# A graph network on one core: rows of 342 and 513 elements for the compares, gather indices two laps ahead

## The diff under test

The last unit's source numbers are stored as two rows of 513, the 513th a filler; `near` becomes 1026 long. In the layer rounds `away` is written and read as three rows of 342 at a pitch of 344, and `oh` written as two rows of 513 at a pitch of 514; matmuls still read 512 of each. In the last round both are used as two rows of 512, and `away` is made once more for it ahead of the round. SyncE loads `idx` two laps ahead, when the gathers of the lap's sixth unit have landed in G; before, it loaded one lap ahead when the lap's second unit came up.

```diff
+NEAR = 2 * (UE + 1)
+AWAY = NEAR // 3 + 2
...
-        near = sb("near", [P, 2 * UE], I32)
-        away = sb("away", [P, LAPS, 2 * UE], I16)
-        oh = sb("oh", [P, OH_SLOTS, 2 * UE], BF16)
+        near = sb("near", [P, NEAR], I32)
+        away = sb("away", [P, LAPS, 3 * AWAY], I16)
+        oh = sb("oh", [P, OH_SLOTS, 2, NEAR // 2 + 1], BF16)
...
+        def near_rows(late):
+            if late:
+                return near[:, :].rearrange("p (h e) -> p h e", h=2)[:, :, 0:UE]
+            return near[:, :].rearrange("p (r e) -> p r e", r=3)
+
+        def away_rows(q, late):
+            if late:
+                return away[:, q, 0:2 * UE].rearrange("p (h e) -> p h e", h=2)
+            return away[:, q, :].rearrange("p (r e) -> p r e", r=3)[:, :, 0:NEAR // 3]
+
+        def hot_rows(n, late):
+            return oh[:, n, :, 0:UE if late else NEAR // 2]
...
                         if j % LAP == 1:
                             sp.wait_ge(s_ready, freed(w, 2))
+                            sp.sem_inc(sp_turn, 1)
                             load_keep(i * LAPS + (q + 1), 1 - q)
-                            sp.wait_ge(b_ready, freed(w, 2))
-                            load_idx(i * LAPS + (q + 1), 1 - q)
                             sp.wait_ge(away_ready, (l * TURNS + i) * LAPS + (q + 1))
+                            sp.sem_inc(sp_turn, 1)
                             load_near(i * LAPS + (q + 1))
+                        if j % LAP == LAP - 2:
+                            sp.wait_ge(gathered[slot(j)], (l * TURNS + i) * 128 + 128)
+                            sp.sem_inc(sp_turn, 1)
+                            load_idx(i * LAPS + (q + 2), q)
                         sp.wait_ge(b_ready, freed(w, 2))
                         sp.dma_start(At[:, j % 2, :], attr_u[i * TURN + j]).then_inc(attr_ready[j % 2], 16)
...
             load_idx(0, 0)
+            load_idx(1, 1)
...
                     load_keep(i * LAPS + (q + 1), 1 - q, keep_next)
-                    sp.wait_ge(b_ready, done(v + LAYERS * UNITS))
-                    load_idx(i * LAPS + (q + 1), 1 - q)
-                    sp.wait_ge(away_ready, (i + LAYERS * TURNS) * LAPS + (q + 1))
+                    sp.wait_ge(away_ready, (i + LAYERS * TURNS) * LAPS + (q + 2))
+                    sp.sem_inc(sp_turn, 1)
                     load_near(i * LAPS + (q + 1))
+                    if not last:
+                        sp.wait_ge(gathered[slot(q * LAP + FETCHED - 1)], i * 128 + (LAYERS * TURNS * 128 + 128))
+                        sp.sem_inc(sp_turn, 1)
+                        load_idx(i * LAPS + (q + 2), q)
...
-                        ins = pe.matmul(psD[D * h:D * h + D, :], pieces[:, a, s, :], oh[:, n, h * UE:(h + 1) * UE],
+                        ins = pe.matmul(psD[D * h:D * h + D, :], pieces[:, a, s, :], oh[:, n, h, 0:UE],
                                         start=(a == 0 and s == 0), stop=False, skip_group_check=True)
...
-                ts(away[:, q, :], near[:, :], node_f[:, 0:1], None, ALU.subtract).then_inc(away_ready, 1)
+                ts(away_rows(q, late), near_rows(late), node_f[:, 0:1], None, ALU.subtract).then_inc(away_ready, 1)
...
-                ts(oh[:, oh_at(q, a), :], away[:, q, :], float(a), None, ALU.is_equal).then_inc(oh_ready, 1)
+                ts(hot_rows(oh_at(q, a), late), away_rows(q, late), float(a), None, ALU.is_equal).then_inc(oh_ready, 1)
...
+            spread(LAYERS * ALL_LAPS, 0, late=True)
+            dve.wait_ge(away_ready, LAYERS * ALL_LAPS + 2)
             for a in range(LAP, LATE[0]):
-                hot(LAYERS * TURNS, 0, a)
+                hot(LAYERS * TURNS, 0, a, late=True)
```

More of the change, by code:

```diff
@@ L60 @@
 PIECES = 3
+NEAR = 2 * (UE + 1)
+AWAY = NEAR // 3 + 2
+assert NEAR % 3 == 0 and NEAR // 2 % 2 == 1
 LATE = (10, 10, 10, 10, 9, 0, 0)
@@ L270, in build @@
         pool_turn = sem("pool_turn")
+        sp_turn = sem("sp_turn")
         pe_turn = sem("pe_turn")
@@ L335, in build @@
         keep_next = keep_d[:, 1:1 + HALF].rearrange("h (l e) -> h l e", e=PAD)
-        rows_l = src_rows.rearrange("(l e) -> l e", e=2 * UE)
+        rows_l = src_rows.rearrange("(l e) -> l e", e=NEAR)
         attr_u = attr.rearrange("c (u e) -> u c e", e=UE)
@@ L1052, in tiles, with spread, hot @@
                 return a[:, c0:c0 + n].unsqueeze(2).broadcast_to([P, n, D])
-            def spread(n, q):
+            def spread(n, q, late=False):
                 dve.wait_ge(near_loaded, n * 16 + 16)
-                ts(away[:, q, :], near[:, :], node_f[:, 0:1], None, ALU.subtract).then_inc(away_ready, 1)
-            def hot(t, q, a):
+                ts(away_rows(q, late), near_rows(late), node_f[:, 0:1], None, ALU.subtract).then_inc(away_ready, 1)
+            def hot(t, q, a, late=False):
                 n = (t * LAPS + q) * NT + a
                 if a == 0:
-                    dve.wait_ge(away_ready, t * LAPS + q + 1)
+                    dve.wait_ge(away_ready, t * LAPS + q + (2 if late else 1))
                 dve.wait_ge(oh_used, freed(n, OH_SLOTS))
-                ts(oh[:, oh_at(q, a), :], away[:, q, :], float(a), None, ALU.is_equal).then_inc(oh_ready, 1)
+                ts(hot_rows(oh_at(q, a), late), away_rows(q, late), float(a), None, ALU.is_equal).then_inc(oh_ready, 1)
             def split(value, ready, count, used, n):
@@ L1222, in late_hot @@
                 for a in late_steps(x):
-                    hot(i + LAYERS * TURNS, q, a)
+                    hot(i + LAYERS * TURNS, q, a, late=True)
             def turn(i, last=False):
@@ L1231, in turn @@
                     if j % LAP == 4 and not (last and j // LAP == LAPS - 1):
-                        spread((i + LAYERS * TURNS) * LAPS + (j // LAP + 1), 1 - j // LAP)
+                        spread((i + LAYERS * TURNS) * LAPS + (j // LAP + 1), 1 - j // LAP, late=True)
+            spread(LAYERS * ALL_LAPS, 0, late=True)
+            dve.wait_ge(away_ready, LAYERS * ALL_LAPS + 2)
             for a in range(LAP, LATE[0]):
-                hot(LAYERS * TURNS, 0, a)
+                hot(LAYERS * TURNS, 0, a, late=True)
             front(0, 0)
@@ L1286 @@
     laps = src.reshape(2, ALL_LAPS, LAP, P, K)[:, :, :FETCHED].transpose(1, 3, 2, 4, 0).reshape(ALL_LAPS, -1)
-    rows = src.reshape(2, ALL_LAPS, LAP, UE)[:, :, FETCHED].transpose(1, 0, 2).reshape(ALL_LAPS, -1)
+    rows = np.zeros((ALL_LAPS, 2, NEAR // 2), np.int32)
+    rows[:, :, :UE] = src.reshape(2, ALL_LAPS, LAP, UE)[:, :, FETCHED].transpose(1, 0, 2)
+    rows = rows.reshape(ALL_LAPS, -1)
     src_seam = src[HALF - 1:]
-    src, src_rows = (np.concatenate([a, a[:1]]).reshape(-1) for a in (laps, rows))
+    src, src_rows = (np.concatenate([a, a[:2]]).reshape(-1) for a in (laps, rows))
     dst = np.full((EP,), N, np.int32)
```

## The program it belongs to

```python
h = relu(layernorm(x))
for l in range(3):
    m = relu(concat([h[dst], h[src], edge_attr]) @ msg_w[l] + msg_b[l])
    agg = segment_sum(m, dst)
    h = relu(concat([h, agg]) @ upd_w[l] + upd_b[l])
x = x + h
h = relu(layernorm(x))
msg = relu(h[src]) + 1e-7                  # e = exp(msg*t - segment max), w = e / segment sum of e
out = segment_sum(msg * w, dst) + h
x = x + relu(out @ W1 + b1) @ W2 + b2
```

## Baseline

| what | value |
|---|---|
| median of three runs | 7868.54 us (7867.98 to 7870.46) |
| profiled execution, its span | 7867.73 us, 7865.9 us |
| TensorE busy (matmul) | 6519.8 us, 83% |
| GpSimd busy | 5753.0 us, 73% |
| VectorE busy | 5236.7 us, 67% |
| compares L1065 | 5488, mean 433 ns |
| gathers L531 | 5376, mean 992 ns |
| `away` L1057 | 112, 128x1024 int16 from int32 |
| mean granted TensorE clock | 0.877 of full |

### Profiler output for the unedited kernel

One profiled execution on the slowest core, in us unless ns is written; L12 is line 12 of the kernel. 1 busy time (PEld: TensorE's weight loads), 2 busy tenths in 40 slices (PEclk: granted clock), 3 DMA queues, 4 the chain that ended last, 5 costly groups with the idle time before them and its releaser, 6 DMA issues. The chain is left out here.

```text
span 7865.9 us, 145823 instructions
## 1 busy us (share of the span) xinstructions
PE 6519.8 (83%) x45919; PEld 3696.5 (47%) x45919; DVE 5236.7 (67%) x9173; ACT 1669.5 (21%) x2928; POOL 5753.0 (73%) x5779
## 2 busy tenths in 40 slices
PE   2699999999579999999949999999985777777777
PEld 1355555555345555555525555555543444444444
DVE  6466666666456666666636666666667888888886
ACT  0011111111111111111111111111113455555453
POOL 3777777777677777777767777777766777777774
PEclk9988999999789998899969999999887888888886
DMA  8344444444234444444414444444432444444442
GB/s 338 79 108 111 108 106 108 107 108 107 56 98 108 108 106 108 111 108 107 107 48 106 107 109 107 108 108 106 108 98 71 131 130 129 130 129 131 129 131 87
DMA packets 1180132, 884.39 MB, mean 112 GB/s; under 512 B 802627, under 2 KB 954886, under 8 KB 1179462
## 3 DMA queue, kind: packets, MB, share of 16 engines
q1 hardware_dynamic: 731414, 318.56, 16.2%
q10 hardware_dynamic: 262720, 361.38, 12.9%
q0 software_dynamic: 185456, 195.90, 11.8%
HBM read 500.86 MB, written 374.35 MB: 111 GB/s over the span
## 5 line engine op out<-in xcount | busy, mean ns | idle before, releaser
L531 POOL DMA_INDIRECT G<-table,idx x5376 | 5334.3, 992 | 1679.7 <-issue 1653.5
L803 PE MATMUL psN<-oh,pieces 128*64 128x512 bf16 x32928 | 3858.8, 392 | 1.0 <-issue 0.6
L803 PEld LDWEIGHTS psN<-oh,pieces 128*64 128x64 bf16 x32928 | 1858.4, 113 | 1761.6 <-issue 219.0
L1065 DVE TENSOR_SCALAR oh<-away 128x1024 bf16<-128x1024 int16 x5488 | 2058.7, 433 | 192.3 <-PE psN L803 115.3
L1101 DVE TENSOR_TENSOR_SCAN afill<-keep,afill,psV 128x512 f32<-128x512 uint8 x588 | 752.3, 1279 | 1002.0 <-PE psV L820 987.3
L626 ACT ACTIVATE psN<-pre 128x512 f32<-128x512 f32 x588 | 353.9, 602 | 2526.8 <-DVE pre L1105 2524.1
L630 ACT ACTIVATE So<-psS 128x512 f32<-128x512 f32 x588 | 351.0, 597 | 2354.6 <-PE psS L844 2354.6
L1105 DVE TENSOR_TENSOR pre<-afill,psB 128x512 f32<-128x512 f32 x504 | 346.6, 688 | 660.1 <-PE psB L829 660.1
L829 PEld LDWEIGHTS psB<-ident,G 128*128 128x128 f32 x4032 | 558.7, 214 | 471.2 <-issue 428.9
L1112 DVE TENSOR_TENSOR_SCAN sT<-keep,sT,psN 128x512 f32<-128x512 uint8 x588 | 747.3, 1271 | 0.0
L820 PE MATMUL psV<-ident,V 128*128 128x128 f32 x2352 | 393.6, 295 | 371.3 <-DMA V<-start_rows 253.2
(11 more groups left out here) (144 smaller groups left out, 3506.2 us busy)
## 6 DMA issues: line engine op xcount, KB each, us to landing
V<-start_rows SPq DMA_DIRECT2D x1176, 128.0 KB
sums<-So ACTq DMA_DIRECT2D x1176, 128.0 KB
numden<-So ACTq DMA_DIRECT2D x392, 256.0 KB
G<-table,idx POOLq DMA_INDIRECT x5376
near<-src_rows SPq DMA_DIRECT2D x112, 512.0 KB
start_rows<-So ACTq DMA_DIRECT2D x32, 1617.0 KB, 12.0
keep<-keep_d SPq DMA_DIRECT2D x226, 224.0 KB
maxima<-big ACTq DMA_DIRECT2D x196, 256.0 KB
```

Source lines behind the costliest of these rows:

```text
L531: pool.indirect_dma_start(out=G[:, g, k, h, :], out_offset=None, in_=table, in_offset=bass.IndirectOffsetOnAxis(ap=idx[:, q, c + 2 * k + h ...
L803: ins = pe.matmul(psD[D * h:D * h + D, :], pieces[:, a, s, :], oh[:, n, h * UE:(h + 1) * UE], start=(a == 0 and s == 0), stop=False, skip_ ...
L1065: ts(oh[:, oh_at(q, a), :], away[:, q, :], float(a), None, ALU.is_equal).then_inc(oh_ready, 1)
```

## On the chip

The edit hardly moved the run time (+0.48%).

| | us | against the kernel before |
|---|---|---|
| before, median of 6 | 7868.26 (7859.24 to 7872.23) | |
| changed, median of 6 | 7905.16 (7897.52 to 7909.13) | 1.0048, 95% interval 1.0035 to 1.0061 |

What follows compares the result with a forecast made beforehand. TensorE was taken to set the pace in the layer rounds; 60 us for the dense unit's compares and 5 in each of three rounds for SyncE's wait, less under 10 for gathers, gave 65 us: 7934 us, range 7875 to 8030.

Steps and rivals of the forecast that it cites:

- the two main terms: In the layer rounds: 60 us for slower compares ahead of the dense unit's scan, and 5 us a round for SyncE's wait.
- SyncE's new wait: First laps of three layer rounds: waiting for the sixth unit's gathers holds V back, an estimated 5 us in each.
- That TensorE and not GpSimd sets the pace: Layer rounds: TensorE sets the pace, waiting only 3.0 us for gathers over 1700 us of the first round; Pool is ahead.
- the rival: Layer rounds: if Pool sets the pace, 48 shorter gathers a lap save 210 us, giving 7660 us; chance of faster 0.17.
- Shorter gathers: Gathers shortened from a mean of 992 ns towards 940 save only at the starts of the rounds, under 10 us.
- The fetched units (the six with gathers) hide the slower compares: Fetched units: seven compares add up to 2.3 us, nearly fitting VectorE's 2.19 us of idling; TensorE's operand is on time.
- the dense unit's term: Dense unit: three slower compares between add and scan lose up to 1.0 us a lap, up to 82 in 84; taken as 60.

## Looking back

### Why the prediction was right, and which of its terms were not

The forecast was slower, 7934 us in a range of 7875 to 8030; the kernel takes 7905, 37 us more than before. The direction and the paths named were right. The sizes of the two main terms were not, and their order was wrong: one came out far smaller, the other larger, so that the sum of 65 us still left the time inside the range. That much is luck.

**The main cause of the 37 us is SyncE's new wait.** Ahead of the sixth unit's loads of At and V it waits until that unit's gathers have landed. In the first lap of the first layer round SyncE got past it at 317.0 us, while TensorE had been ready for that V since 313.1. TensorE waited 8.9 us for it, and the first dense unit (the seventh of the lap, which has no gathers) came 7.4 us later; 9.0 and 6.9 us more were lost at the starts of the next two rounds. The new index loads alone, on the kernel before, cost 26 us (ratio 1.0029, interval 1.0018 to 1.0041). The change with this one wait moved behind the dense unit's loads took 7873.2 us, 1.0007 (0.9998 to 1.0016) of the time before. The prediction had this term at 15 us, 5 a round: right in kind, but with the index loads alone it came to 26 between the medians and 23 by the ratio.

**That TensorE and not GpSimd sets the pace** was right. GpSimd's gathers became shorter, from a mean of 992 to 956 ns, and the time only went up; at the end of the first round it idled 104.9 us where it had idled 40.0. So the rival, 210 us saved by shorter gathers if GpSimd set the pace, did not come.

**Shorter gathers were to save at the starts of the rounds only, under 10 us.** The traces agree: with the changed rows alone the stretches up to the first dense units of the three rounds were 3.2 us shorter in sum, and with the wait moved 9.1 us, in one profiled execution of each.

**The fetched units (the six with gathers) hide the slower compares**, as forecast. Seven compares at 680 instead of 419 ns are 1.8 us more. A fetched unit repeated every 7.91 us before (2010.27 - 2002.36 in the first round) and every 7.92 after (1500.38 - 1492.46). Even `away`, which rose from 746 to 1272 ns and which the prediction did not price, disappears there.

**The step that failed is the dense unit's term.** The prediction took 60 us for 84 laps in which three slower compares stand ahead of the scan that TensorE waits for. The wait did grow as said, by 0.78 us a lap and 64 us in all; the error was to count it as time lost. The stretch behind it shortened: in the lap shown the transposes went from 1.13 to 0.81 us and the next unit's 42 matmuls from 6.16 to 5.59, because the granted clock there was 0.56 and 0.66 where it had been 0.50. Over the first round's 27 laps TensorE waited 20.5 us more for that scan and was busy 20.7 us less. The changed rows alone, with the index loads as before, cost 9 us (1.0011, interval 1.0002 to 1.0020). The same delay made by an unrelated reduce ahead of the scan, with compares and loads untouched, cost 7 us (1.0009, interval 1.0000 to 1.0018). Removing the compares from ahead of the scan shortened the wait to 2.80 us, and the clock went back to half: the first round's 27 laps took 1702.3 us. With waits of 2.80, 3.04, 3.82 and 3.84 us a lap of the first round took 63.05, 63.01, 63.15 and 63.16 us. There, a wait that stands on the path was worth almost nothing, either way. In the third round of the changed kernel the clock gave back less, and its 27 laps took 1715.2 us against 1701.7; why that round differs stays open.

**The compares and the gathers.** With three rows read and two written a compare took 680 ns; in the last round of the same kernel, with two rows on both sides, 435 in the mean. The Trainium skill, "VectorE: DVE Perf Modes", section "What auto-detection actually checks", wants the outermost counts of source and destination both even or equal for the two-port modes. The trace agrees with it. The gathers shortened with the rows and not with the loads: with the changed rows alone the longest of the first round took 962 ns, with the index loads alone 1417, as before the change. The Trainium skill, "SBUF — State Buffer", section "Who interferes with whom", has VectorE in a two-port mode and GpSimd shut each other out of a shared port pair. The traces agree with it. `away`, read and written as three rows, took 1272 ns against 746. The Trainium skill's section on the modes, named above, would leave it a two-port mode, as the counts are equal. The trace differs. The rows of `near`, its source, touch each other and those of `away` don't; whether the source counts as one run of 1026 was not tried.

**The earlier index loads** gave no time that shows. In the last round GpSimd's waits for indices, 21.1 us before, were gone, and from the last dense unit of the layer rounds to the end it took 1983.3 us against 1983.7.

### What to carry to other kernels

Ahead of a wait put into an in-order DMA queue, list what else stands behind it in that queue: here a wait for gathers held back the loads of an operand that was needed sooner and cost 26 us, and moving it behind the loads of that unit and the next took the cost away. Before a wait of TensorE is priced at its length, look at the granted clock behind it; where the engine comes back at half clock, the matmuls that follow can run faster after a longer wait and slower after a shorter one, and pay most of the difference. And speeding up an engine that is ahead only made it wait longer at the end of the round, here 104.9 us instead of 40.0.

### What the runs showed of the hardware that was not expected

TensorE's clock gave back nearly all of a 0.8 us longer wait: with the wait 64 us longer in all the kernel took 9 us more, with 70 us 7 more. After 3.04 us of idling the transposes ran at 1.2 GHz from the start (1.13 us) and half clock held into the next unit's matmuls; after 3.8 us they often still ran at 2.4 GHz at first (0.74 to 0.81 us) and the stretch at half clock was shorter, in the laps shown. It was not so in every lap. In the first round the transposes behind the dense wait took over 1.05 us in 27 of 28 laps before and in 5 after; in the changed kernel's third round it was 14 of 28, behind the same wait of 3.82 us, and that round's 27 laps took 1715.2 us against 1701.7 before. What decides when the clock falls stays open; no run here isolates it.
